# Another order of the setup in an attention and expert block on 8 cores: loads, identity casts, gates, warming matmuls, and the layout of x

## The chip, the cores and the metric

The kernel runs on the 8 cores of one Trainium2 chip. Each core works on a sequence of its own and nothing passes between cores. The metric is the device time in microseconds (us) of the slowest core.

## The reference

Each core gets x of 512 rows and 128 features and one conditioning vector c. Float32 throughout.

```python
mod = (silu(c) @ wmod).reshape(6, 1, 128)      # sa, ca, ga, sb, cb, gb
ga, gb = sign(ga) * max(|ga|, 0.25), the same for gb
h = layernorm(x) * (1 + ca) + sa
# q, k: h through a projection, rotary, gelu; v from a latent of 32; 16 heads of 8; causal softmax
x = x + ga * attention(h)
h = layernorm(x) * (1 + cb) + sb
# 16 experts, the 8 best of each row weighted, and one shared expert
x = x + gb * experts(h)
```

## The kernel before

**Tiling.** x sits in `xt` with its rows on 128 partitions, four tiles of 128 columns side by side. The work after the setup is done in two halves of 256 rows. Attention handles four heads ("a quad") at a time; a stacked product gives the queries (`q_stack`) and the keys (`k_stack`) of a quad.

**Order.** Every engine has a program written in order, with semaphores between them. The setup, up to the first stacked queries, is written out by hand. What follows comes from `work_orders()`, a list scheduler that takes a duration for each step and, in `free`, when each engine is first free.

**The setup of before, in order.**

- SP issues the loads x, `mod_sb` (c and all six blocks of wmod, 769 columns), `proj_sb` (projections and the identity), `trig_sb` (rotary tables), the mask, and the large weights.
- DVE (VectorE) computes the first layer norm (`xn`, L560), takes the first modulation from PSUM to `mods` (L570, L571), writes `hT` (L575), casts the identity to `identb` and `identr` (L577, L578), works out the gates (L581 to L588), then multiplies each projection by its rotary table (L593).
- POOL (GpSimd) clears `sel`, `vpad`, `mcol` and `ckv`, copies the identity into `sel` (L283, six casts), clears quads 1 and 2 of `k_stack` (L286), adds the two rotary parts of the queries (L290), and clears quad 3.
- ACT (ScalarE) computes silu(c) (`cs_cols`, L370), copies the gates (L377, L378), then applies the gelu twice to the queries and twice to the keys (L382 exact, L383 rounded to `qk_hi`), then the latent `ckv` (L388).
- PE (TensorE) runs warming matmuls (`keep_warm`, L782, on a buffer of zeros), the modulation (L789), the transposes of `xn` (L795), the gates (L798), the four projections (L803), the latent (L804), more warming, and the first stacked queries (L809, L810). Those wait for `qk_lo`, the difference of exact and rounded (L599).

**Names that come up later.** `mcol` holds the row maxima, cast on DVE (L651) once per quad; POOL meanwhile splits the expert weights into high and low parts (L310) and scales them (L316). `xs` is the attention output that PE turns back (L897).

## Time and profile before

| | us |
|---|---|
| median of 3 runs | 127.88 |
| the 3 runs | 126.64, 127.88, 138.08 |
| span of the profiled execution, its slowest core (core 3) | 125.1 |
| spans of the 8 cores | 123.2 to 125.1 |
| TensorE busy on core 3 | 113.9 (91% of the span) |
| VectorE, ScalarE, GpSimd busy | 91.8, 81.1, 69.5 |

The page gives the span of the profiled execution, from the first instruction to the last, and no time of its own for it. The median of the runs lies 2.8 us above that span and the fastest run 1.5 us. All three stand for what lies around the instructions, which the change doesn't touch. The 138.08 is a disturbed run and isn't used.

### The profile page before, as it was taken

How to read it: one execution, taken by the hardware profiler on the slowest of the kernel's cores; microseconds unless marked ns; L12 is line 12 of the kernel's file. 1: busy time of each engine (PE TensorE's matmuls, PEld its weight loads, DVE VectorE, ACT ScalarE, POOL GpSimd, SP SyncE). 2: the span in 40 equal slices, each digit the busy share in tenths (PEclk: the TensorE clock that was granted, in tenths of full speed). 3: DMA queues.
4: the chain of work that ended last, by engine and by line, in shares of the span. 5: the costliest groups of instructions: out<-in, count | busy, mean ns of one | idle time of the engine just before them, and what ended most of it. 6: DMA issues, size and time to landing. Idle time of an engine off the chain costs nothing.

```text
span 125.1 us, 2563 instructions; the slowest of 8 cores (123.2 to 125.1 us)
## 1 busy us (share of the span) xinstructions
PE 113.9 (91%) x856; PEld 84.6 (68%) x856; DVE 91.8 (73%) x242; ACT 81.1 (65%) x199; POOL 69.5 (56%) x109
## 2 busy tenths in 40 slices
PE   5969985899859999999999999999999999999970
PEld 2256323463646666677656688899998989999960
DVE  5778985499999866757897785437876897777751
ACT  4052039999957145677664878748659977888860
POOL 8619379997897624305050230804677785556660
PEclk9986999999997799999999999999999999999998
DMA  2999992000340000000000000000000001000001
GB/s 84 161 299 308 317 337 123 0 5 3 74 96 0 0 3 5 0 0 0 0 5 0 0 5 0 3 0 5 0 0 0 3 5 42 0 0 0 5 0 42
DMA packets 2872, 6.03 MB, mean 48 GB/s; under 512 B 395, under 2 KB 2092, under 8 KB 2476
## 3 DMA queue, kind: packets, MB, share of 16 engines
q1 hardware_dynamic: 2860, 5.88, 16.2%
q8 instruction: 7, 0.11, 0.4%
q14 instruction: 5, 0.04, 0.1%
HBM read 5.09 MB, written 0.26 MB: 43 GB/s over the span
## 4 chain that ended last, share of the span: by engine, by line
PE 59%; DVE 13%; POOL 8%; issue 7%; DMA 5%; ACT 4%; SPq 1%; POOLq 1%; DVEq 0%
PE banks L868 10%; PE banks L967 9%; PE banks L882 9%; PE banks L843 8%; DMA proj_sb<-in_proj 5%; PE banks L950 5%; PE banks L952 5%; PE banks L951 5%; DVE mx L638 3%; POOL k_stack L286 3%; DVE k_stack L618 3%; PE banks L845 2%; DVE mcol L651 1%; PE banks L853 1%; ACT q_stack L392 1%
## 5 line engine op out<-in xcount | busy, mean ns | idle before, releaser
L336 POOL TENSOR_TENSOR xt<-xt,qk 128x256 f32<-128x256 f32 x33 | 24.2, 733 | 15.0 <-ACT qk L483 13.1
L638 DVE TENSOR_REDUCE mx<-banks 128x1 f32<-128x512 f32 (+3 forms) x44 | 26.6, 638 | 6.9 <-PE banks L845 6.6
L444 ACT ACTIVATE probs<-banks 128x384 f32<-128x384 f32 (+1 forms) x48 | 23.9, 526 | 11.3 <-PE banks L868 10.7
L323 POOL TENSOR_SCALAR_AFFINE_SELECT probs<-probs 128x256 f32<-128x256 f32 x32 | 12.8, 408 | 29.1 <-ACT probs L444 29.0
L967 PE MATMUL banks<-wd_raw,hid 128*128 128x128 f32 x136 | 20.7, 278 | 0.6 <-DVE hid L731 0.5
L483 ACT ACTIVATE qk<-banks,comb 128x128 f32<-128x128 f32 x62 | 19.3, 368 | 3.0 <-PE banks L967 1.3
L722 DVE SCALAR_TENSOR_TENSOR qk<-qk,banks 128x256 f32<-128x256 f32 x34 | 14.2, 417 | 8.0 <-ACT qk L468 8.0
L868 PE MATMUL banks<-qm_stack,k_stack 128*128 128x256 f32 x96 | 19.2, 301 | 0.2
L843 PE MATMUL banks<-k_stack,q_stack 128*128 128x512 f32 (+1 forms) x44 | 19.3, 468 | 0.0
L967 PEld LDWEIGHTS banks<-wd_raw,hid 128*128 128x128 f32 x136 | 17.8, 190 | 1.2 <-DVE hid L731 0.9
L731 DVE TENSOR_TENSOR hid<-qk,banks 128x256 f32<-128x256 f32 x34 | 14.2, 419 | 3.7 <-PE banks L967 1.3
L468 ACT ACTIVATE qk<-banks 128x256 f32<-128x256 f32 x34 | 13.1, 386 | 4.7 <-PE banks L952 2.6
L868 PEld LDWEIGHTS banks<-qm_stack,k_stack 128*128 128x128 f32 x96 | 14.3, 195 | 2.8 <-issue 1.2
L882 PE MATMUL banks<-probs,vpad 128*32 128x256 f32 (+1 forms) x192 | 12.6, 353 | 0.0
L782 PE MATMUL banks<-probs 128*128 128x512 bf16 x34 | 11.1, 465 | 1.3 <-DVE probs L518 1.3
L950 PE MATMUL banks<-qk_hi,wg_hi 128*128 128x256 f32 x34 | 12.1, 356 | 0.0
L845 PE MATMUL banks<-mask_sb,identb 128*128 128x128 bf16 (+2 forms) x44 | 11.5, 262 | 0.0
L843 PEld LDWEIGHTS banks<-k_stack,q_stack 128*128 128x128 f32 x44 | 8.9, 203 | 3.1 <-DVE mx L638 1.6
L952 PE MATMUL banks<-qk_hi,wu_hi 128*128 128x256 f32 x34 | 9.6, 281 | 0.0
L950 PE MATMUL banks<-qk_hi,wu_hi 128*128 128x256 f32 x34 | 9.5, 280 | 0.0
L951 PE MATMUL banks<-qk_hi,wu_lo 128*128 128x256 f32 x34 | 9.5, 280 | 0.0
L952 PE MATMUL banks<-qk_hi,wg_hi 128*128 128x256 f32 x34 | 9.5, 280 | 0.0
(126 smaller groups left out, 211.0 us busy)
## 6 DMA issues: line engine op xcount, KB each, us to landing
wg_raw<-in_wg SPq DMA_DIRECT2D x1, 1088.0 KB, 11.0
wu_raw<-in_wu SPq DMA_DIRECT2D x1, 1088.0 KB, 13.1
wd_raw<-in_wd SPq DMA_DIRECT2D x1, 1088.0 KB, 15.3
trig_sb<-in_trig SPq DMA_DIRECT2D x1, 512.0 KB, 8.4
k_stack<-trig_sb SPq DMA_DIRECT2D x4, 128.0 KB, 2.5
mod_sb<-in_mod SPq DMA_DIRECT2D x1, 384.5 KB, 5.3
proj_sb<-in_proj SPq DMA_DIRECT2D x1, 339.0 KB, 6.8
xt<-in_x SPq DMA_DIRECT2D x1, 256.0 KB, 3.1
```

Source lines behind the costliest of these rows:

```text
L336: pool.tensor_tensor(y, y, ye[:, n % 2, :], ALU.add).then_inc(pool_sum, 1)
L444: act.activation(dst, unit_tile(u)[:, 0:dst.shape[1]], ACT.Exp, scale=SCALE).then_inc(act_units, 1)
L483: ins = act.activation(ye[:, n % 2, cols], b_y(n)[:, cols], ACT.Copy, scale=comb[:, HN * h + t, e - 1:e])
L638: v.tensor_reduce(dst, tile_.rearrange("p (a c) -> p a c", a=dst.shape[1]), AX.X, ALU.max).then_inc(dve_rows, 1)
L722: v.scalar_tensor_tensor(out=th[:, n % 2, :], in0=th[:, n % 2, :], scalar=1.0, in1=b_gu(n)[:, 0:HT], op0=ALU.add, op1=ALU.mult).then_inc(d ...
L843: mm(dst, q_stack[:, g, m * P:cols], k_stack[:, g, heads[0]:heads[-1] + 1, 0:cols], start=True, stop=False, skip_group_check=True)
L868: last = mm(unit_tile(u)[:, HT * j:HT * (j + 1) - q0], k_stack[:, g, k % LANES, block * P:(block + 1) * P], qm_stack[:, quad(h, g) % 2, q0 ...
L882: last = mm(b_attn(h)[LANE * c:LANE * (c + 1), HT * gp + q0:HT * (gp + 1)], vpad[:, j, LANES * g + c, :], probs[h][:, g % 2, c, P_AT[h][j] ...
L950: mm(dst, hi[:, e, :], h2_hi[:, cols], start=(m == 0), stop=False, skip_group_check=True)
L951: mm(dst, lo[:, e, :], h2_hi[:, cols], start=False, stop=False, skip_group_check=True)
L952: last = mm(dst, hi[:, e, :], h2_lo[:, cols], start=False, stop=True, skip_group_check=True)
L967: last = mm(b_y(n)[:, P * t:P * (t + 1)], hid[:, n % 2, P * t:P * (t + 1)], wd_gb[:, n % NF, :], start=True, stop=True)
```

## The change

- **Loads.** The columns of c and of the first two modulation blocks (`MOD_FIRST`, 257 of 769) are loaded from ACT's queue. The remaining 512 columns follow on SP's queue behind the rotary tables, with a semaphore of their own (`gate_loaded`).
- **x.** Two neighbouring rows of x go to one partition, in one piece of 1,024 bytes. `hT` is written through a reordered view of PSUM, so its columns are in the order of the rows; the turn back of `xs` reads every second column, and the stores of the result use the new order.
- **DVE.** It no longer casts the identity. The two `mods` operations of the first modulation stand ahead of the four `normed` operations. The gates (`signed_gates`) stand between the first and the second `qk_lo`.
- **ACT.** It clears `vpad`, casts the identity, and copies the second modulation to `mods`. The latent (`latents`) becomes a step of the scheduler.
- **PE.** 14 warming matmuls ahead of the modulation instead of 13, 11 behind it instead of 1, 4 behind the transposes instead of 3, and 9 instead of 8 ahead of the queries. The gates and the second modulation stand behind the projections.
- **POOL.** It clears quad 1 of `k_stack` in the first microseconds, `ckv` and `mcol` behind the six casts, and quads 2 and 3 behind the rotary addition.

The core of the diff:

```diff
@block.sync
-            sp.dma_start(xt[:, :, :], x.rearrange("(n p) e -> p n e", p=P)).then_inc(x_loaded, 16)
-            sp.dma_start(mod_sb[:, :], mod_in).then_inc(mod_loaded, 16)
+            sp.dma_start(xt[:, :, :].rearrange("p (h n) e -> p h n e", h=HALVES), x.rearrange("(h p n) e -> p h n e", p=P, n=HN)).then_inc(x_loaded, 16)
             sp.dma_start(proj_sb[:, :], proj_in).then_inc(proj_loaded, 16)
             sp.dma_start(trig_sb[:, :, :], trig).then_inc(trig_loaded, 16)
+            sp.dma_start(mod_sb[:, MOD_FIRST:MOD_COLS], mod_in[:, MOD_FIRST:MOD_COLS]).then_inc(gate_loaded, 16)
...
@block.gpsimd
             pool.memset(sel[:, :, :, :].bitcast(F32), 0.0).then_inc(pool_zero, 1)
-            pool.memset(vpad[:, :, :, :], 0.0).then_inc(pool_zero, 1)
-            pool.memset(mcol[:, :, :].bitcast(F32), 0.0).then_inc(pool_zero, 1)
-            pool.memset(ckv[:, :], 1.0).then_inc(pool_ones, 1)
+            pool.memset(k_stack[:, 1, :, :].bitcast(F32), 0.0).then_inc(pool_keys, 1)
...
-            for g in range(1, QUADS):
-                pool.memset(k_stack[:, g, :, :].bitcast(F32), 0.0).then_inc(pool_zero, 1)
-                if g == 2:
+            pool.memset(ckv[:, :], 1.0).then_inc(pool_ones, 1)
+            pool.memset(mcol[:, :, :].bitcast(F32), 0.0).then_inc(pool_zero, 1)
...
@block.scalar
+            act.dma_start(mod_sb[:, 0:MOD_FIRST], mod_in[:, 0:MOD_FIRST]).then_inc(mod_loaded, 16)
+            act.memzero(vpad[:, :, :, :].rearrange("p n h w -> p (n h w)")).then_inc(act_zero, 1)
             act.wait_ge(mod_loaded, 16)
...
+            act.wait_ge(proj_loaded, 16)
+            act.activation(identr[:, :], ident, ACT.Copy).then_inc(act_const, 1)
+            act.activation(identb[:, :], ident, ACT.Copy).then_inc(act_const, 1)
             act.wait_ge(pe_mods, 2)
+            act.activation(mods[:, 2:3], b_mod2[:, 0:1], ACT.Copy).then_inc(act_gates, 1)
+            act.activation(mods[:, 3:4], b_mod2[:, 1:2], ACT.Copy, bias=1.0).then_inc(act_gates, 1)
             act.activation(gates[:, :, :], b_gates, ACT.Copy).then_inc(act_gates, 1)
...
@block.vector
+            v.tensor_scalar(hT[:, :].rearrange("p (h q n) -> p h q n", h=HALVES, n=HN), b_hT.rearrange("p (h n q) -> p h q n", h=HALVES, n=HN),
+                            mods[:, 1:2], mods[:, 0:1], ALU.mult, ALU.add).then_inc(dve_hT, 1)
-            v.tensor_copy(identb[:, :], ident).then_inc(dve_const, 1)
-            v.tensor_copy(identr[:, :], ident).then_inc(dve_const, 1)
...
             low_part(0)
+            signed_gates()
             low_part(1)
...
@block.tensor
-            for k, m in enumerate((0, 1, 3, 4)):
+            for k, m in enumerate((0, 1)):
...
-            keep_warm(1)
+            keep_warm(11)
...
+            keep_warm(4)
...
+            pe.wait_ge(gate_loaded, 16)
+            for k, m in enumerate((3, 4)):
+                mm(b_mod2[:, k:k + 1], wmod[:, m, :], cs_cols[:, 0:1], start=True, stop=True)
...
-                        last = nc.tensor.transpose(b_even(h)[:, P * m:P * (m + 1)], xs[:, h, HT * gp + P * t:HT * gp + P * (t + 1)], ident)
+                        last = nc.tensor.transpose(b_even(h)[:, P * m:P * (m + 1)], xs[:, h, HT * gp + t:HT * (gp + 1):HN], ident)
```

**ACT, from its first instruction to the first stacked queries.** The rows of before (`mod_sb` in row 6 is the buffer that holds the size of the gates):

```order
2 L370 ACTIVATE cs_cols<-mod_sb 128x128
3 L373 ACT_TABLE_LOAD
4 L373 ACTIVATE idle<-cs_cols 128x1
5 L377 ACTIVATE gates<-banks 128x256
6 L378 ACTIVATE mod_sb<-banks 128x256
7 L382 ACTIVATE qk<-probs 128x512
8 L383 ACTIVATE qk_hi<-probs 128x512
9 L382 ACTIVATE qk<-probs 128x512
10 L383 ACTIVATE qk_hi<-probs 128x512
11 L388 ACTIVATE ckv<-banks,proj_sb 32x512
12 L392 ACTIVATE q_stack<-banks 128x512 x2
```

The rows of the changed kernel at the same place:

```order
3 L374 ACTIVATE vpad<-vpad 128x2048
4 L376 ACT_TABLE_LOAD
5 L376 ACTIVATE cs_cols<-mod_sb 128x128
6 L379 ACT_TABLE_LOAD
7 L379 ACTIVATE idle<-cs_cols 128x1
8 L382 ACTIVATE identr<-proj_sb 128x128
9 L383 ACTIVATE identb<-proj_sb 128x128
10 L386 ACTIVATE mods<-banks 128x1
11 L387 ACTIVATE mods<-banks 128x1
12 L388 ACTIVATE gates<-banks 128x256
13 L389 ACTIVATE mod_sb<-banks 128x256
14 L393 ACTIVATE qk<-probs 128x512
```

Clearing `vpad` has moved ahead of `cs_cols`, and two casts and two copies ahead of the first gelu; rows 10 to 13 wait for PE's second group of modulation products.

**PE, up to the first stacked queries.** Before:

```order
1 L782 MATMUL banks<-probs 128x512 x13
2 L789 MATMUL banks<-cs_cols,mod_sb 128x1 x4
3 L782 MATMUL banks<-probs 128x512
4 L795 MATMUL banks<-proj_sb,xn 128x128 x4
5 L798 MATMUL banks<-mod_sb,cs_cols 128x128 x2
6 L782 MATMUL banks<-probs 128x512 x3
7 L803 MATMUL banks<-hT,proj_sb 128x512 x4
8 L804 MATMUL banks<-hT,proj_sb 32x512
9 L782 MATMUL banks<-probs 128x512 x8
```

And in the changed kernel:

```order
1 L794 MATMUL banks<-probs 128x512 x14
2 L801 MATMUL banks<-cs_cols,mod_sb 128x1 x2
3 L794 MATMUL banks<-probs 128x512 x11
4 L807 MATMUL banks<-proj_sb,xn 128x128 x4
5 L794 MATMUL banks<-probs 128x512 x4
6 L812 MATMUL banks<-hT,proj_sb 128x512 x4
7 L814 MATMUL banks<-hT,proj_sb 32x512
8 L817 MATMUL banks<-cs_cols,mod_sb 128x1 x2
9 L819 MATMUL banks<-mod_sb,cs_cols 128x128 x2
10 L794 MATMUL banks<-probs 128x512 x9
```

The gates (`banks<-mod_sb,cs_cols`) stood ahead of the projections and now stand behind the latent.

**POOL, behind its first memset.** In the changed kernel the casts of the identity are followed by two small memsets, and the two large ones stand behind the rotary addition:

```order
7 L277 MEMSET k_stack 128x2048
8 L285 CAST sel<-proj_sb 128x16x8 x6
9 L287 MEMSET ckv 33x512
10 L288 MEMSET mcol 128x512
11 L291 ISA
12 L291 TENSOR_TENSOR probs<-probs 128x512
13 L293 MEMSET k_stack 128x2048 x2
```

In before the six casts were followed by two memsets of `k_stack` and only then by the addition.

## Rows read from the trace of the kernel before

**Rows 1.** The page: the span, and the granted clock in 40 slices.

```profile
span 125.1 us, 2563 instructions; the slowest of 8 cores (123.2 to 125.1 us)
PEclk9986999999997799999999999999999999999998
```

**Rows 2.** Timeline of core 3, DVE and POOL (start us, duration us, engine, line).

```profile
8.79 1.48 POOL L283 CAST sel<-proj_sb 128x128 fp32r<-128x128 f32 x6 [3.52 <-DMA proj_sb<-in_proj]
10.20 3.54 POOL L286 MEMSET k_stack<- 128x2048 f32 x2
10.66 3.17 DVE L577 CAST identb<-proj_sb 128x128 bf16<-128x128 f32 x1
14.93 2.72 DVE L593 SCALAR_TENSOR_TENSOR probs<-banks,proj_sb,trig_sb 128x512 f32<-128x512 f32 x4
16.41 1.27 POOL L290 TENSOR_TENSOR probs<-probs 128x512 f32<-128x512 f32 x1 [2.66 <-DVE probs L593]
```

**Rows 3.** Timeline of core 3, ACT.

```profile
6.58 0.31 ACT L370 ACTIVATE cs_cols<-mod_sb 128x128 f32<-128x128 f32 x1 [4.49 <-DMA mod_sb<-in_mod]
6.90 1.28 ACT L373 ACT_TABLE_LOAD   x1
10.71 0.38 ACT L377 ACTIVATE gates<-banks 128x256 f32<-128x256 f32 x1 [2.31 <-PE banks L798]
17.71 0.63 ACT L382 ACTIVATE qk<-probs 128x512 f32<-128x512 f32 x1 [6.34 <-POOL probs L290]
```

**Rows 4.** Timeline of core 3, PE; a float32 product is recorded as two passes.

```profile
1.26 4.76 PE L782 MATMUL banks<-probs 128*128 128x512 bf16 x13 [1.26 <-DVE probs L518]
6.94 1.05 PE L789 MATMUL banks<-cs_cols,mod_sb 128*128 128x1 f32 x8 [0.92 <-ACT cs_cols L370]
8.70 1.12 PE L795 MATMUL banks<-proj_sb,xn 128*128 128x128 f32 x4 [0.47 <-DMA proj_sb<-in_proj]
9.61 1.06 PE L798 MATMUL banks<-mod_sb,cs_cols 128*128 128x128 f32 x4
10.46 1.45 PE L782 MATMUL banks<-probs 128*128 128x512 bf16 x3
11.74 3.60 PE L803 MATMUL banks<-hT,proj_sb 128*128 128x512 f32 x8
15.27 1.04 PE L804 MATMUL banks<-hT,proj_sb 128*32 128x512 f32 x2
19.80 0.47 PE L809 MATMUL banks<-qk_hi,sel 128*128 128x512 f32 x1 [1.65 <-DVE qk_lo L599]
```

**Rows 5.** Core 3: DVE's layer norms and hT, PE behind mcol, all casts of mcol.

```profile
7.41 1.11 DVE L560 TENSOR_SCALAR xn<-xt,mv,rstd 128x128 f32<-128x128 f32 x4
9.93 0.81 DVE L575 TENSOR_SCALAR hT<-banks,mods 128x512 f32<-128x512 f32 x1 [1.28 <-PE banks L795]
...
37.05 0.36 PE L853 MATMUL banks<-q_stack,identr 128*128 128x256 f32 x1 [1.29 <-DVE mcol L653]
...
93.00 1.66 POOL L336 TENSOR_TENSOR xt<-xt,qk 128x256 f32<-128x256 f32 x2
93.08 0.99 DVE L560 TENSOR_SCALAR xn<-xt,mv,rstd 128x128 f32<-128x128 f32 x2 [0.23 <-POOL rstd L353]
...
L651 DVE CAST mcol<-mx x8: 165/174/1005, 29.4 to 71.3; 128x8 fp32r<-128x8 f32 x8
```

**Rows 6.** DMA issues: KB, us from issue to landing.

```profile
mod_sb<-in_mod SPq DMA_DIRECT2D x1, 384.5 KB, 5.3
proj_sb<-in_proj SPq DMA_DIRECT2D x1, 339.0 KB, 6.8
```

**Rows 7.** Spans and mean clock of two cores, and core 2's clock row.

```profile
core 2: 123.2 us, clock 0.980
core 3: 125.1 us, clock 0.970
...
PEclk9995999999999999999999999999999999999997
```

More of the change, by code:

```diff
@@ L283, in _ @@
                     pool.tensor_copy(dst, src).then_inc(pool_sel, 1)
-            for g in range(1, QUADS):
-                pool.memset(k_stack[:, g, :, :].bitcast(F32), 0.0).then_inc(pool_zero, 1)
-                if g == 2:
-                    pool.wait_ge(dve_rot, 2)
-                    pool.tensor_tensor(rot[:, 0, 0, :], rot[:, 0, 0, :], rot[:, 0, 1, :], ALU.add).then_inc(pool_rotated, 1)
+            pool.memset(ckv[:, :], 1.0).then_inc(pool_ones, 1)
+            pool.memset(mcol[:, :, :].bitcast(F32), 0.0).then_inc(pool_zero, 1)
+            pool.wait_ge(dve_rot, 2)
+            pool.tensor_tensor(rot[:, 0, 0, :], rot[:, 0, 0, :], rot[:, 0, 1, :], ALU.add).then_inc(pool_rotated, 1)
+            for g in range(2, QUADS):
+                pool.memset(k_stack[:, g, :, :].bitcast(F32), 0.0).then_inc(pool_keys, 1)
+            pool.wait_ge(act_zero, 1)
             for r in range(2):
@@ L488, in _ @@
                     queries(step[1])
+                elif step[0] == "latents":
+                    latents()
                 elif step[0] == "keys":
@@ L566, in _ @@
                 newton(range(NT), *ln1)
+            dve.wait_ge(pe_mods, 1)
+            v.tensor_copy(mods[:, 0:1], b_mod[:, 0:1]).then_inc(dve_mods, 1)
+            v.tensor_scalar(mods[:, 1:2], b_mod[:, 1:2], 1.0, None, ALU.add).then_inc(dve_mods, 1)
             normed(xt, range(NT), *ln1)
-            dve.wait_ge(pe_mods, 1)
-            v.tensor_copy(mods[:, 0:4:2], b_mod[:, 0:4:2]).then_inc(dve_mods, 1)
-            v.tensor_scalar(mods[:, 1:4:2], b_mod[:, 1:4:2], 1.0, None, ALU.add).then_inc(dve_mods, 1)
@@ L572, in _ @@
             dve.wait_ge(dve_mods, 2)
             dve.wait_ge(pe_hT, 1)
-            v.tensor_scalar(hT[:, :], b_hT, mods[:, 1:2], mods[:, 0:1], ALU.mult, ALU.add).then_inc(dve_hT, 1)
-            v.tensor_copy(identb[:, :], ident).then_inc(dve_const, 1)
-            v.tensor_copy(identr[:, :], ident).then_inc(dve_const, 1)
-            dve.wait_ge(act_gates, 2)
-            v.tensor_scalar(sign[:, :, :], gates[:, :, :], 0.0, 2.0, ALU.is_ge, ALU.mult).then_inc(dve_gates, 1)
-            v.tensor_scalar(size[:, :, :], size[:, :, :], 0.25, None, ALU.max).then_inc(dve_gates, 1)
@@ L583, in _ @@
-            dve.wait_ge(dve_gates, 2)
-            v.scalar_tensor_tensor(out=gates[:, :, :], in0=sign[:, :, :], scalar=-1.0, in1=size[:, :, :],
-                                   op0=ALU.add, op1=ALU.mult).then_inc(dve_gates, 1)
-            dve.wait_ge(dve_gates, 3)
-            v.tensor_scalar(gates[:, 1, :], gates[:, 1, :], 0.5, None, ALU.mult).then_inc(dve_gates, 1)
+            v.tensor_scalar(hT[:, :].rearrange("p (h q n) -> p h q n", h=HALVES, n=HN), b_hT.rearrange("p (h n q) -> p h q n", h=HALVES, n=HN),
+                            mods[:, 1:2], mods[:, 0:1], ALU.mult, ALU.add).then_inc(dve_hT, 1)
@@ new lines, in signed_gates @@
+            def signed_gates():
+                dve.wait_ge(act_gates, 4)
+                v.tensor_scalar(sign[:, :, :], gates[:, :, :], 0.0, 2.0, ALU.is_ge, ALU.mult).then_inc(dve_gates, 1)
+                v.tensor_scalar(size[:, :, :], size[:, :, :], 0.25, None, ALU.max).then_inc(dve_gates, 1)
+                dve.wait_ge(dve_gates, 2)
+                v.scalar_tensor_tensor(out=gates[:, :, :], in0=sign[:, :, :], scalar=-1.0, in1=size[:, :, :],
+                                       op0=ALU.add, op1=ALU.mult).then_inc(dve_gates, 1)
+                dve.wait_ge(dve_gates, 3)
+                v.tensor_scalar(gates[:, 1, :], gates[:, 1, :], 0.5, None, ALU.mult).then_inc(dve_gates, 1)
@@ L796, in _ @@
             last.then_inc(pe_hT, 1)
+            keep_warm(4)
+            pe.wait_ge(dve_hT, 1)
+            for k in range(4):
+                mm(b_rot(k), wqkv[:, k, :], hT[:, :], start=True, stop=True).then_inc(pe_proj, 1)
+            pe.wait_ge(dve_mods, 2)
+            mm(b_kv[0:DC, :], proj_sb[:, PROJ_KV:PROJ_BQK], hT[:, :], start=True, stop=True).then_inc(pe_proj, 1)
+            pe.wait_ge(gate_loaded, 16)
+            for k, m in enumerate((3, 4)):
+                mm(b_mod2[:, k:k + 1], wmod[:, m, :], cs_cols[:, 0:1], start=True, stop=True)
             for k, m in enumerate((2, 5)):
@@ L799, in _ @@
             last.then_inc(pe_mods, 1)
-            keep_warm(3)
-            pe.wait_ge(dve_hT, 1)
-            for k in range(4):
-                mm(b_rot(k), wqkv[:, k, :], hT[:, :], start=True, stop=True).then_inc(pe_proj, 1)
-            mm(b_kv[0:DC, :], proj_sb[:, PROJ_KV:PROJ_BQK], hT[:, :], start=True, stop=True).then_inc(pe_proj, 1)
-            keep_warm(8)
+            keep_warm(9)
             def parts(dst, t, g):
@@ L1090, in work_orders @@
     flat = add("sp", 5000, ("keys",), act_k)
-    pe_v = add("pe", 872, ("values",), ("pe", ("keys", 0)))
+    ckv = add("act", 660, ("latents",), ("act", ("queries", 0)))
+    pe_v = add("pe", 872, ("values",), ("pe", ("keys", 0)), ckv)
     dve_v = add("dve", 660, ("values",), pe_v)
```

42 lines of the change are left out of this document (23 added, 19 removed).

## The prediction

> **What bounds the kernel now.** I read the page first: over 125.1 us TensorE is busy almost throughout from 40 us on, and its clock is granted in full except for two dips [rows 1]. From 40 us on the change leaves the kernel's work as it is, but for the order of a few instructions and eight strided reads. So it can bring only what the first 40 us give up, and how much of that arrives at the end.
>
> Then the timeline of the setup, engine by engine, asking at each step which of its inputs came last. The first gelu starts at 17.71 [rows 3], released by POOL's rotary addition, which ran from 16.41; that waited for two of the four rotations on DVE, which began at 14.93 [rows 2]. The first projection had long been done, since PE's began at 11.74 [rows 4]. What held DVE was the cast of the identity: it began at 10.66, took 3.17 us for 128 columns, and ended at 13.83, just behind two large memsets of POOL that ended at 13.74 [rows 2]. So DVE stood behind POOL. The gates fill the 1.10 us from 13.83 to 14.93. The casts and the gates together hold the rotations back by 4.3 us, but for what PE itself needs.
>
> The Trainium skill (SBUF — State Buffer, Who interferes with whom) says that DVE and POOL share a port pair, that the instruction that issues first has it for its whole length, and that copies and casts on DVE take part in this. The 3.17 us row agrees. It also names `tensor_scalar`; that is weighed below.
>
> **The change part by part,** on core 3, the slowest.
>
> *Loads.* The last of proj's 339 KB lands at 8.66, mod's 384.5 KB at 6.6 [rows 6], so 339 KB took 2.1 us. 256 KB less ahead of proj are worth 1.6 us at that rate, and less if the queues overlap; I take proj at 7.7, between 7.1 and 8.2. Two rows of x in one piece may land x earlier by a few tenths or not at all (0 to 0.4 us); no row shows this size. I take 0, since the chain below hangs on `cs_cols` rather than on x.
>
> *ACT ahead of silu.* The load of c can land early now, but ACT first issues it (about 0.5 us, from 0.81), loads a table (1.28 us [rows 3]), clears 2,048 columns, and loads another table (1.28). No row shows a clear on ACT. Its nearest is the gelu of 512 columns, 0.63 us [rows 3]: four of them are 2.5 us, and below that POOL's 1.77 us for the same tile [rows 2]. I take 2.3, being nearer ACT's own row: `cs_cols` starts at 0.8 + 0.5 + 1.3 + 2.3 + 1.3 = 6.2 (5.7 to 6.5), where it was 6.58. Here the early load is mostly spent on the clear.
>
> *PE to hT.* Three warming matmuls took 1.45 us at half clock, 0.48 each [rows 4], so I take 0.22 to 0.24 for one at full clock. 14 of them end near 6.25, as 13 ended at 6.02 [rows 4]. The modulation is now two products, half of the 1.05 us [rows 4], so it ends at about 7.0. Eleven more end at 9.4 to 9.6. They cover the wait for xn and proj, but since PE works in order they are also what the transposes wait for. The transposes took 1.12 us for four, partly at half clock (they lie in the slices of the first dip, 6.3 to 12.5 [rows 1, 4]), so I take 0.65 at full clock: hT can start at 10.1, where it was 9.93 [rows 5]. Nothing is gained up to here. The reordered view of hT costs between 0 and, if the stride halved DVE's rate, 0.8 us; I take 0, because DVE takes one element at a time from PSUM in any case (0.81 us for 512 columns, and 2.72 for four rotations of the same length [rows 2, 5]).
>
> *Projections.* Before, three warming matmuls held them up at half clock (1.45 us). Four at full clock take 0.9 and fit under hT's 0.81. Projections start at about 11.0 instead of 11.74, a gain of 0.7, and end at 14.6 (3.60 [rows 4]); the latent at 15.6. DVE rotates as they come, and the rotary addition can run from 13.6 to 14.9. The identity casts (3.17 us on DVE) are off the path altogether: on ACT they lie under the wait for PE.
>
> *The gates, which are the new wait.* The gelus could start at 14.9, but on ACT they now stand behind four copies that wait for the second modulation and the gates, and on PE those stand behind the latent. The second modulation is two products (0.5 us); the gates took 1.06 in the dip and half of that at full clock [rows 4]. They end at 16.7. ACT's four copies follow: two of one column and two of 256 columns, which take 0.38 each [rows 3], with overlap about 1.0 us together. First gelu at 17.6 (17.1 to 17.9), where it was 17.71. So of some 3 us freed on DVE, 0.1 remains on this core. Queued behind this wait are all four gelus, and behind them both `qk_lo` and the first query product, 2.09 us behind the gelu [rows 3, 4].
>
> *Behind it.* The gates on DVE (1.10 us) stand between the two `qk_lo`. The second is needed for the first stacked key, which PE reaches about 3 us after the first query, so they are hidden; without that cover they would cost 1.1. One weight split less stands ahead of the first keys on ACT, but the latent stands there instead: below 0.1 us net. POOL gets the gates about 5 us later, but only needs them when it is done clearing, so its weight work starts about 1 us later than before. That work is not due until the experts.
>
> *Turn back.* Eight weight loads with a stride of two columns: at most 0.14 us each more, 1.1 us together; I take 0, as the weight load lies under a matmul.
>
> *On other cores.* The cores differ in the clock: core 3 has two dips and takes 125.1, core 2 one and takes 123.2 [rows 1, 7]. A dip in the setup halves PE's rate where PE waits anyway, and most of its cost is hidden. A dip at 37.5 to 44 us, where PE sets the pace, isn't (the two slices with a 7 [rows 1]). Ahead of it PE waits 1.29 us for a cast of mcol [rows 5], and that wait is not removed.
>
> *Sum.* 0.1 at the gelu, 0.1 at the keys, and 0.1 to 0.2 for a setup that depends less on when mod lands: 0.3 to 0.4 us off the slowest core's span, 124.7. Its distance to the median of the runs is 2.8 us: **127.5 us**, own range 126.4 to 128.4, which takes in both ends of the costs above. The difference of 0.3% is no change as far as this kernel's measurement can tell (about 2%, 2.6 us).
>
> **The rivals.**
>
> *A, slower: POOL's run blocks the layer norm.* The cast of mcol took up to 1.005 us where it mostly takes 0.174, and a layer norm operation at 93.08, started while a POOL addition was running, shows two in 0.99 us, against four in 1.11 when POOL was idle [rows 5]. So `normed` can be blocked too. Before, POOL's casts began at 8.79, behind the last of `normed` (7.41 to 8.52). Now proj lands near 7.7 and `normed` begins at about 7.65, behind two mods operations of one column (0.17 at most, as the shortest cast of mcol, and overlapping). If POOL is first, it runs six casts and two memsets without a break (1.48 us, and twice 0.44, a quarter of the 1.77 per large memset [rows 2]), until 10.1. Nothing shows DVE admitted between POOL instructions in a row: the identity cast waited for both memsets. `normed` would then end at 11.2 and hT start at 11.4, not 10.1: 1.3 us more, **128.8 us**. It decides from the point where proj lands ahead of `normed` on the slowest core. For it speaks that 7.1 to 8.2 lies on both sides of 7.65; against it that DVE's operations overlap and may keep the port once they have it.
>
> The skill's rule (same page and section), "Whoever issues first gets the shared pair for the whole instruction", gives just this result if POOL is first, and none if DVE is.
>
> *B, faster: the dips go.* More warming keeps PE busy from 1.3 to 16.7, so no dip falls in the setup. If PE's wait for the mcol cast moves so that no core dips at 39 either, the slowest core is like core 2, 123.2 [rows 7], less 0.4: 122.8 and 2.8 is **125.6 us**. Against it: eight cores must all be spared, and the wait for the mcol cast stays.
>
> *C, slower: a cast of mcol meets POOL's weight work earlier.* POOL's work comes 1 us later and in another order. One more cast that waits for a whole POOL instruction costs up to 1.8 instead of 0.17 us, on DVE, which sets the pace between 26 and 38 us: up to 1.6, typically 1.0, **128.5 us**.
>
> *D: the warming doesn't do what it says.* The dip falls in the projections. The digits 8 and 6 of the first dip, in slices of 3.13 us, are 1.3 to 1.9 us of lost clock [rows 1], which the projections would take longer: with 1.6, 129.1 us.
>
> **How the numbers follow.** Forecast 0.45, A 0.20, B 0.14, C 0.10, D 0.04, and 0.07 for what I haven't seen. The likeliest gives 127.5. Faster by over 2% is below 125.3: half of B and a little of the rest, 0.09. Slower by over 2% is above 130.4: A with C or D together, 0.07. The range takes most of B and all of A, C and D singly: 125.4 to 129.5.
>
> **What would show it.** In the changed profile: `cs_cols` near 6.2; full clock from 5 to 17 us; `normed` in 1.1 us (against A, where it takes over 2); the rotary addition done by 15 while ACT still waits for PE until 16.7; the first gelu at 17.6; the first query product at 19.7. The forecast is wrong if the gelu starts before 16.5, if `normed` is blocked, or if the cores' spans shrink by more than the shift at the first query, which would be the clock or the casts of mcol.

## The result, and the profile after

The changed kernel took **137.57 us** (median of 6 runs, 137.3 to 137.68) where the one before took 127.24 in the same measurement: a ratio of **1.081, with an interval of 1.075 to 1.087**. The forecast was 127.5, between 125.4 and 129.5. It missed by 10 us, on the other side of the 2% bound.

The page of the profiled execution, which took 137.5 us (of before: [rows 1]):

```profile
span 135.8 us, 2597 instructions; the slowest of 8 cores (124.3 to 135.8 us)
PE 129.0 (95%) x871; PEld 95.7 (71%) x871; DVE 90.2 (66%) x240; ACT 85.1 (63%) x205; POOL 67.9 (50%) x108
PEclk9999988888888888888888888888888888888886
```

The clock row says it at once. The forecast expected it to lose its dips to half clock. It lost them on this core, but from the sixth slice on it reads 8 to the end. Spans and mean clock by core (of before: [rows 7]):

```profile
core 0: 135.3 us, clock 0.835
core 1: 135.8 us, clock 0.830
...
core 5: 135.4 us, clock 0.830
core 6: 126.4 us, clock 0.986
core 7: 124.3 us, clock 0.992
```

Six cores at 0.83 take 135 to 136 us. The two at 0.99 execute the same instructions in 124.3 and 126.4. So the 11.5 us between cores 1 and 7 are hardly the schedule. Core 1 in stretches (the stretch and its length, busy time of PE, PEld, DVE, ACT and POOL with the number of instructions, then the granted clock, DMA share and GB/s), and below it core 7:

```profile
15.50:16.00 0.50, 0.50 (x3) 0.10 (x2) 0.43 (x1) 0.00 (x0) 0.50 (x2) 1.00 0.76 244
16.00:16.50 0.50, 0.50 (x3) 0.03 (x1) 0.47 (x2) 0.00 (x0) 0.50 (x1) 0.89 1.17 418
16.50:17.00 0.50, 0.50 (x5) 0.50 (x5) 0.50 (x1) 0.00 (x0) 0.50 (x1) 0.81 0.83 296
...
60.00:80.00 20.00, 20.00 (x169) 13.63 (x162) 14.54 (x50) 11.62 (x26) 4.17 (x10) 0.81 0.01 2
```

```profile
16.00:16.50 0.50, 0.50 (x6) 0.50 (x7) 0.44 (x1) 0.00 (x0) 0.50 (x1) 1.00 1.04 400
...
60.00:80.00 20.00, 20.00 (x205) 14.39 (x208) 14.98 (x52) 14.49 (x34) 5.55 (x14) 1.00 0.01 2
```

On core 1 the granted clock ("the grant") goes from 1.00 to 0.81 between 16.0 and 16.5, with every engine but ACT at work, and is 0.81 in all later stretches. From 60 to 80 us, where PE never stops, it completes 169 matmuls where core 7 completes 205. Such a stretch is on neither of the two levels (1.2 and 2.4 GHz): it is 0.81 of the upper one. The mean matmul of one group in that stretch is 327 ns on core 1 and 294 on core 7, which is less of a difference than the counts show:

```profile
L884 PE MATMUL banks<-qm_stack,k_stack 128*128 128x256 f32 (+1 forms) x38 | 8.5, 327 | 0.0
```

```profile
L884 PE MATMUL banks<-qm_stack,k_stack 128*128 128x256 f32 (+1 forms) x41 | 8.1, 294 | 0.0
```

Over the 6 executions, 20 of the 24 pairs of cores (0 and 1, 2 and 3, 4 and 5, 6 and 7) had this stretch, always both cores of a pair, and at least two pairs each time. For reading the rest: most kernels here, the one before too, have now and then a run that such a pair or a late dip lengthens, and the ratios leave those runs out where enough others remain; of the changed kernel every run had such pairs, so they stay in.

The Trainium skill (TensorE: Matmul & The Clock Gate, Seeing it yourself) has this level: a peak-current limiter that takes the clock to 13/16 while the load lasts, once three cores of a die run dense matmuls. 13/16 is 0.8125, and the 0.81 of the rows agrees. The Trainium skill says that the whole die is taken; here the rows show pairs, and in core 1's run one die had a pair with it and a pair without. The measurement decides: pairs.

**The schedule** can be read on core 7, which kept its clock (of before: [rows 2 to 5]). ACT, then PE, DVE and POOL:

```profile
2.56 1.91 ACT L374 ACTIVATE vpad<-vpad 128x2048 uint32<-128x2048 uint32 x1
5.78 0.31 ACT L376 ACTIVATE cs_cols<-mod_sb 128x128 f32<-128x128 f32 x1
17.03 0.17 ACT L386 ACTIVATE mods<-banks 128x1 f32<-128x1 f32 x1 [9.03 <-PE banks L819]
17.67 0.65 ACT L393 ACTIVATE qk<-probs 128x512 f32<-128x512 f32 x1
```

```profile
1.26 5.66 PE L794 MATMUL banks<-probs 128*128 128x512 bf16 x14 [1.26 <-DVE probs L531]
11.22 3.70 PE L812 MATMUL banks<-hT,proj_sb 128*128 128x512 f32 x8
16.30 0.69 PE L819 MATMUL banks<-mod_sb,cs_cols 128*128 128x128 f32 x4
19.78 0.47 PE L825 MATMUL banks<-qk_hi,sel 128*128 128x512 f32 x1 [0.85 <-DVE qk_lo L610]
```

```profile
4.43 0.87 DVE L550 BATCH_NORM_STATS2 stats<-xt 128x6 f32<-128x128 f32 x4 [1.09 <-DMA xt<-in_x]
6.80 1.48 POOL L285 CAST sel<-proj_sb 128x128 fp32r<-128x128 f32 x6 [2.46 <-DMA proj_sb<-in_proj]
8.12 1.74 DVE L573 TENSOR_SCALAR xn<-xt,mv,rstd 128x128 f32<-128x128 f32 x4
32.43 1.83 POOL L314 TENSOR_TENSOR wg_lo<-wg_raw,wg_hi 128x768 fp32r<-128x768 f32 x1 [0.78 <-ACT wg_hi L446]
32.54 1.75 DVE L663 CAST mcol<-mx 128x8 fp32r<-128x8 f32 x1
```

The gelu starts at 17.67 (forecast 17.6) and the first query product at 19.78 (19.7), after ACT waited 9.03 us for the gate products, as the forecast had it. Two things cost more: the layer norms took 1.74 us where they took 1.11, with POOL's run beside them, and a cast of mcol took 1.75 us, inside POOL's weight work. PE waits 1.5 us for `mcol` on this core, against 1.29 before [rows 5].

### The profile page after: what moved, and what is told of

The parts are those of the page before. It is cut to its first block, busy times and chain, and to the rows that moved or that the text cites. A ratio compares the mean times of both kernels' runs of the same rounds, so it can differ in the third digit from the quotient of the medians.

```text
span 135.8 us, 2597 instructions; the slowest of 8 cores (124.3 to 135.8 us)
## 1 busy us (share of the span) xinstructions
PE 129.0 (95%) x871; PEld 95.7 (71%) x871; DVE 90.2 (66%) x240; ACT 85.1 (63%) x205; POOL 67.9 (50%) x108
## 4 chain that ended last, share of the span: by engine, by line
PE 82%; DVE 9%; ACT 3%; issue 2%; POOLq 1%; POOL 1%; DVEq 0%
PE banks L983 13%; PE banks L884 10%; PE banks L898 10%; PE banks L859 7%; PE banks L794 7%; PE banks L966 7%; PE banks L968 7%; PE banks L967 7%; DVE mx L650 3%; PE banks L812 3%; PE banks L861 2%; DVE k_stack L630 1%; DVE mcol L663 1%; PE banks L869 1%; PE banks L825 1%
## 5 line engine op out<-in xcount | busy, mean ns | idle before, releaser
L455 ACT ACTIVATE probs<-banks 128x384 f32<-128x384 f32 (+1 forms) x48 | 23.8, 525 | 15.6 <-PE banks L884 15.3
L983 PE MATMUL banks<-wd_raw,hid 128*128 128x128 f32 x136 | 23.8, 310 | 0.4 <-DVE hid L743 0.4
L983 PEld LDWEIGHTS banks<-wd_raw,hid 128*128 128x128 f32 x136 | 20.8, 222 | 0.6 <-DVE hid L743 0.6
L859 PE MATMUL banks<-k_stack,q_stack 128*128 128x512 f32 (+1 forms) x44 | 20.7, 499 | 0.0
L884 PE MATMUL banks<-qm_stack,k_stack 128*128 128x256 f32 x96 | 20.7, 322 | 0.0
L884 PEld LDWEIGHTS banks<-qm_stack,k_stack 128*128 128x128 f32 x96 | 16.2, 223 | 2.9 <-ACT probs L455 1.7
L794 PE MATMUL banks<-probs 128*128 128x512 bf16 x49 | 15.8, 474 | 1.3 <-DVE probs L531 1.3
L898 PE MATMUL banks<-probs,vpad 128*32 128x256 f32 (+1 forms) x192 | 14.5, 399 | 0.0
L966 PE MATMUL banks<-qk_hi,wg_hi 128*128 128x256 f32 x34 | 13.2, 388 | 0.0
L861 PE MATMUL banks<-mask_sb,identb 128*128 128x128 bf16 (+2 forms) x44 | 12.2, 278 | 0.0
L794 PEld LDWEIGHTS banks<-probs 128*128 128x128 bf16 x49 | 5.4, 119 | 8.2 <-issue 5.6
L968 PE MATMUL banks<-qk_hi,wg_hi 128*128 128x256 f32 x34 | 10.4, 304 | 0.0
L966 PE MATMUL banks<-qk_hi,wu_hi 128*128 128x256 f32 x34 | 10.3, 304 | 0.0
```

What stands on the lines that cost most here:

```text
L455: act.activation(dst, unit_tile(u)[:, 0:dst.shape[1]], ACT.Exp, scale=SCALE).then_inc(act_units, 1)
L794: mm(dst, warm[:, 0:P], warm, start=True, stop=True)
L859: mm(dst, q_stack[:, g, m * P:cols], k_stack[:, g, heads[0]:heads[-1] + 1, 0:cols], start=True, stop=False, skip_group_check=True)
L884: last = mm(unit_tile(u)[:, HT * j:HT * (j + 1) - q0], k_stack[:, g, k % LANES, block * P:(block + 1) * P], qm_stack[:, quad(h, g) % 2, q0 ...
L898: last = mm(b_attn(h)[LANE * c:LANE * (c + 1), HT * gp + q0:HT * (gp + 1)], vpad[:, j, LANES * g + c, :], probs[h][:, g % 2, c, P_AT[h][j] ...
L966: mm(dst, hi[:, e, :], h2_hi[:, cols], start=(m == 0), stop=False, skip_group_check=True)
```

## The experiments

Chips differ, as the last three groups show. So kernels are compared within one group, which ran on one chip with the kernel before beside it. The medians are those of all runs. "Pairs" counts pairs of cores with a mean clock below 0.84.

```
group  kernel                 median (runs)  ratio to before [interval]  pairs
1      changed                137.57 (6)     1.081 [1.075, 1.087]        20 of 24
2      a_warm_before          129.91 (4)     1.021 [1.012, 1.029]         1 of 16
2      b_warm_after           127.13 (10)    1.001 [0.997, 1.005]         0 of 40
2      a_eleven_to_one        129.07 (12)    1.014 [1.010, 1.019]         5 of 48
2      a_eleven_to_six        137.12 (6)     (all with a pair)           10 of 24
3      a_four_to_none         137.32 (6)     1.082 [1.073, 1.091]        18 of 24
3      a_gates_ahead          133.05 (4)     1.035 [1.026, 1.043]         1 of 16
3      a_clears_ahead         132.45 (5)     (not given)                  2 of 20
3      b_warm_casts           126.66 (10)    0.996 [0.992, 0.999]         1 of 40
4      a_loads_before         127.62 (10)    1.007 [1.003, 1.010]         1 of 40
4      a_clears_behind_hT     137.18 (6)     (not given)                  5 of 24
4      a_nine_to_none         128.93 (4)     1.014 [1.007, 1.022]         1 of 16
4      a_loads_gates_before   128.15 (10)    1.010 [1.006, 1.014]         0 of 40
5      after_again (changed)  137.44 (4)     1.083 [1.079, 1.087]        15 of 16
5      a_nine_again           138.77 (4)     1.092 [1.089, 1.096]        16 of 16
5      a_loads_again          137.23 (5)     (all with a pair)            9 of 20
5      a_pool_before          136.03 (4)     (not given)                  2 of 16
6      after_third (changed)  127.60 (5)     1.009 [1.005, 1.012]         0 of 20
6      a_loads_gates_again    128.21 (4)     1.013 [1.010, 1.016]         0 of 16
```

The kernel before was at 126.7, 126.8, 127.0, 126.9 and 126.7 us in groups 2 to 6, with one pair below 0.84 in 65 runs. In group 1, where the changed kernel was first measured, one of its 6 runs took 138.08.

### Group 2: warming alone, reordering alone

Theory W: the longer warming brings the fall. Theory R: the rest of the new order does.

```
a_warm_before:    keep_warm 14/11/4/9 -> 13/1/3/8 in the changed kernel
b_warm_after:     keep_warm 13/1/3/8 -> 14/11/4/9 in the kernel before
a_eleven_to_one:  keep_warm(11) -> keep_warm(1) in the changed kernel
a_eleven_to_six:  keep_warm(11) -> keep_warm(6) in the changed kernel
```

> The changed kernel with the warming counts of the kernel before (13, 1, 3 and 8 instead of 14, 11, 4 and 9), everything else as changed. Theory W (the extra warming keeps all eight cores at full clock in the setup, and that is what brings the granted clock down to 0.81 from 16 us to the end): the 0.81 stretch is gone or falls in few executions, a half-clock dip is back between 8 and 13 us, and the time is 126 to 128 us. Theory R (the rest of the new order, for instance projections that start while more transfers run, brings it down): 0.81 from about 16 us as before, 136 to 138 us.

> The kernel before with nothing changed but the warming counts (14, 11, 4 and 9 instead of 13, 1, 3 and 8). Theory W: the granted clock falls to 0.81 from some 16 us on in most executions, 136 to 139 us. Theory R: no stretch at 0.81, 126 to 129 us (the eleven matmuls, 2.4 us at full clock, can delay the transposes by some 1 us).

> The changed kernel with 1 warming matmul instead of 11 behind the modulation, the other counts as changed. If the ten matmuls alone decide (theory W in its narrow form): no stretch at 0.81, 126 to 128 us. If the small additions (14 for 13, 4 for 3, 9 for 8) are enough, or theory R holds: 136 to 138 us.

> The changed kernel with 6 warming matmuls instead of 11 behind the modulation: half the dose. Theory W with a dose: fewer executions or fewer cores at 0.81 than the changed kernel, which had it in six of six, or a later start of the stretch; a time between 127 and 137 us. Theory R: 136 to 138 us as with 11.

All four on one chip. The order of before with the full warming had no pair at 0.81 in 40, so W alone fails. The changed order went from 1 in 16 to 5 in 48 to 10 in 24 as the warming grew, so R alone fails too, and within the changed order more warming came with more falls. How strong this is can't be said exactly: in the order of the record, the first four runs of a_eleven_to_one all had a pair at 0.81 and only one of the later eight did, so part of the step to a_eleven_to_six can lie in the time of the run.

The order without the warming isn't free either. Core 5 of a_warm_before, its clock row and its projections:

```profile
PEclk9995599999997799999999999999999999999999
12.09 5.61 PE L812 MATMUL banks<-hT,proj_sb 128*128 128x512 f32 x8
```

The dip to half clock, from some 9.3 to 16 us, takes in most of the projections: 5.61 us for what takes 3.70. That is rival D of the forecast, at the upper end of its size (1.3 to 1.9). The kernel is 2.1% slower than the one before.

### Group 3: a break, the gate products, POOL's clears, a better kernel

```
a_four_to_none:  -keep_warm(4)
a_gates_ahead:   mods 3, 4 and gate products back ahead of keep_warm(4); all of mod by ScalarE's queue
a_clears_ahead:  POOL's k_stack[2], [3] clears moved ahead of pool.wait_ge(dve_rot, 2)
b_warm_casts:    b_warm_after, and both identity casts moved from DVE to ACT
```

> The changed kernel without the 4 warming matmuls between the transposes of x and the projections, so that TensorE stands idle for about 0.9 us after 10.9 us. Theory 1 (the grant falls to 0.81 only where TensorE has been busy without a break since the start): the break ends it, no core has a stretch at 0.81, time 126 to 129 us, with a dip to half clock possible in the projections. Theory 2 (the fall comes from what the other engines and the memory do together with TensorE at 15 to 18 us, the warming ahead of it does not matter): still 137 us. Theory 3 (the more cores at full clock together, the likelier): between, part of the runs at 137.

> The changed kernel with all of mod loaded by ScalarE's queue and the products for mods 3 and 4 and the gates ahead of the projections again, as before the change; the warming stays at 14/11/4/9. If the two float32 products with their weights, run right behind the projections while POOL clears k_stack and DVE rotates, bring the fall to 0.81 at 16 us, it is gone: 126.5 to 128.5 us. If the order on TensorE has nothing to do with it: 137 us.

> The changed kernel with POOL's two clears of k_stack put ahead of its rotary add (into its idle time from 9.8 to 14.7 us) instead of behind it. If the clears beside the latent and gate products tip the grant at 16 us, the fall is gone and the time is 126.5 to 128.5 us; if not, it stays at 137 us.

> The kernel before with the warming of the change (14/11/4/9) and the two identity casts on ScalarE; order of loads, of TensorE and of POOL as before. The DVE stall of 3.2 us beside POOL's clear is gone, but ScalarE's casts stand ahead of the gates, at 8 to 10 us, in its idle time. If only the casts and the warming were needed for the gain: 125.5 to 127.5 us, first gelu at 17.0 to 17.6. If the casts on ScalarE are what tips the grant: 136 to 138 us.

With a break of 0.98 us in PE's work ahead of the projections 18 of 24 pairs still fell. Theory 1 of that run is refuted. The changed kernel didn't run beside it at that time, so whether the break made the fall rarer or more frequent isn't known.

The next two showed few pairs, but they also moved the cores apart (projections start between 12.2 and 15.8 us, and 10.6 and 16.2), so they don't settle the cause. In a_gates_ahead it is the load of all of mod by ACT's queue: the statistics of x start between 5.24 and 7.77 us. Core 6 of a_clears_ahead, DVE and POOL, shows what moved them there:

```profile
8.95 0.52 POOL L287 MEMSET ckv<- 33x512 f32 x1
9.07 5.00 DVE L573 TENSOR_SCALAR xn<-xt,mv,rstd 128x128 f32<-128x128 f32 x4
9.41 0.52 POOL L288 MEMSET mcol<- 128x512 f32 x1
9.88 3.54 POOL L291 MEMSET k_stack<- 128x2048 f32 x2
```

The four layer norms take 5.00 us, from 9.07, inside the first of these memsets, to 14.07, behind the last. One of the four alone took 4.43 us, where no memset takes more than 1.8. That is the mechanism of rival A, at three times its price: DVE wasn't let in between POOL's instructions. On core 4 of the same run the four started at 8.05, beside POOL's casts and ahead of its memsets, and took 1.10 us. In the changed kernel proper POOL's run is short at this point, so only a part of it occurs (1.74).

b_warm_casts is the best kernel here: 0.996 [0.992, 0.999]. Its core 5:

```profile
8.03 0.29 ACT L376 ACTIVATE identr<-proj_sb 128x128 fp32r<-128x128 f32 x1
9.46 3.54 POOL L286 MEMSET k_stack<- 128x2048 f32 x2
12.03 1.12 DVE L582 TENSOR_SCALAR mod_sb<-gates 128x256 f32<-128x256 f32 x1 [0.25 <-ACT mod_sb L382]
13.98 2.72 DVE L594 SCALAR_TENSOR_TENSOR probs<-banks,proj_sb,trig_sb 128x512 f32<-128x512 f32 x4
16.77 0.63 ACT L386 ACTIVATE qk<-probs 128x512 f32<-128x512 f32 x1 [4.77 <-POOL probs L290]
```

The cast takes 0.29 us on ACT where it took 3.17 on DVE [rows 2]. The first gelu starts at 16.77 on this core, the earliest of the eight (16.77 to 17.97); in the changed kernel it is 17.67 to 18.52. But the casts have no part in that: in b_warm_after, where they are still on DVE, the first gelu starts between 16.74 and 18.00. Its core 0 has:

```profile
11.16 1.69 DVE L577 CAST identb<-proj_sb 128x128 bf16<-128x128 f32 x1
13.96 2.72 DVE L593 SCALAR_TENSOR_TENSOR probs<-banks,proj_sb,trig_sb 128x512 f32<-128x512 f32 x4
```

The cast began later in POOL's memsets there, which ended at 12.77, and held DVE for 1.69 us only. The rotations started at 13.96. With the casts on ACT they start at 13.98, since the first gate operation is held by the same memsets (1.12 us). So the earlier gelu isn't owed to the casts. What they are worth at the end isn't known either: b_warm_after, at 1.001 [0.997, 1.005], ran on another chip. One of the 10 runs of b_warm_casts had a pair at 0.83, too, and took 137.51.

### Group 4: loads, clears, late warming

```
a_loads_before:        SP loads x, mod (whole), proj, trig, ...; none by ScalarE's queue
a_clears_behind_hT:    as a_clears_ahead, with pool.wait_ge(dve_hT, 1) ahead of the clears
a_nine_to_none:        -keep_warm(9)
a_loads_gates_before:  a_loads_before, and mods 3, 4 and gate products ahead of keep_warm(4)
```

> The changed kernel with the loads of before: x, then all of mod, proj and trig on SP's queue, none on ScalarE's; everything else as changed. If the order of the loads (x landing at 4.2 to 5.4 us, the silu columns at 5.8) brings the cores into the fall to 0.81 at 16 us: the fall is rare and the time is 127 to 129 us. If the loads have nothing to do with it: 137 us. The shift of cs_cols to 6.3 to 6.7 us costs at most 0.3 us by itself.

> The changed kernel with POOL's two clears of k_stack run right behind hT (about 10.5 to 14 us) and its rotary add behind them, as before the change, instead of the clears behind the add at 16 us. Unlike the version with the clears right behind the casts, VectorE's normed operations are out of their way. If the clears beside the latent and gate products tip the grant, the fall is gone and the time is 126.5 to 128.5 us; if not, 137 us.

> The changed kernel without the 9 warming matmuls behind the gate products, so that TensorE stands idle from about 17 to 19.8 us. The fall to 0.81 begins at 15.8 to 16.5 us, ahead of them, so both theories on its cause leave it where it is. If a break lets the grant rise again, the stretch at 0.81 ends there and the time is 126 to 130 us; if the level, once fallen, stays whatever TensorE does, it is 137 us, and with a dip to half clock added up to 139.

> The changed kernel with the loads of before and the products for mods 3 and 4 and the gates ahead of the projections again; the casts on ScalarE, the clear of vpad on ScalarE, POOL's order, two rows of x to a partition and the warming as changed. If the place of the gate products matters for the fall to 0.81: 126.5 to 128.5 us here, beside 137 for the one with only the loads put back. If it is POOL's order or the clears that matter: both at 137.

Read alone, this group says that the loads and even the nine late matmuls cause the fall. The second can't be: the fall begins at 16.0, and in that kernel nothing is different until 16.8. The changed kernel hadn't run on this chip, so it had to be set beside them. One thing the group does show: with POOL's two clears ahead of its rotary addition and the layer norms not blocked (1.11 to 1.96 us in the profiled run), five of the six runs of a_clears_behind_hT fell, each on one pair. So the clears beside the gate products aren't needed for the fall.

The group also shows how little an earlier first query is worth by itself. With loads and gates back in place it starts at 17.0 to 18.6 us on the eight cores of a_loads_gates_before, where it starts at 19.3 to 20.5 in the changed kernel at full clock (after_third, group 6). Yet the kernel isn't faster than a_loads_before: 1.010 [1.006, 1.014] and 1.007 [1.003, 1.010]. Its PE waits for DVE's row maxima instead: 1.1 us for `mx` on each core and 1.0 to 2.3 for `mcol`, where after_third has none to speak of for `mx` and 0.9 to 1.4 for `mcol`.

### Group 5: the changed kernel beside them

```
after_again:    the changed kernel
a_nine_again:   a_nine_to_none
a_loads_again:  a_loads_before
a_pool_before:  vpad, mcol, ckv cleared on POOL ahead of its casts, k_stack[1], [2] ahead of its rotary add
```

> The changed kernel once more, on the same chip as the next three. If the fall to 0.81 belongs to the kernel, about 137.5 us and most pairs of cores at 0.83; if it belonged to the chip of the first measurement, 127 to 129 us in most runs.

> The changed kernel without the 9 warming matmuls behind the gate products, beside the changed kernel on one chip. If these 9 take part in the fall (it came in one run of 4 without them): 128 to 130 us, with a dip to half clock in the first query products. If the fall is all decided by 16 us, ahead of them: 137 us.

> The changed kernel with the loads of before, beside the changed kernel on one chip. If the order of the loads makes the difference (the silu columns no longer at 5.8 us on every core, so the cores of a pair start their projections further apart): 127 to 129 us in most runs. If the chip made it: 137 us.

> The changed kernel with the clears of before: vpad, mcol and ckv on POOL ahead of its casts, two parts of k_stack ahead of its rotary add, one behind, none on ScalarE; loads, casts and TensorE as changed. The silu columns then come when mod lands, not when ScalarE's clear ends. If cores in step, which that clear brings about, are what makes the fall frequent: rare, 128 to 132 us (POOL's clears may hold up the normed operations by 1 to 3 us). If the warming and the loads suffice: 137 us or more.

On this chip the version without the nine matmuls fell in 16 pairs of 16, and the loads of before brought it from 15 of 16 to 9 of 20. So much of group 4's low numbers came with its chip or its hour: a conclusion on the nine matmuls from them alone would have been wrong. In a_nine_again PE also stands idle in the fallen stretch. Core 0:

```profile
18.00:19.00 1.00, 0.00 (x0) 0.00 (x0) 0.00 (x0) 1.00 (x3) 1.00 (x3) 0.81 0.80 331
19.00:20.00 1.00, 0.00 (x0) 0.00 (x0) 0.61 (x2) 1.00 (x3) 0.16 (x3) 0.53 0.29 122
20.00:21.00 1.00, 0.78 (x2) 0.71 (x3) 0.93 (x5) 0.32 (x1) 0.00 (x0) 0.50 0.00 0
...
24.00:40.00 16.00, 15.22 (x67) 9.28 (x67) 13.57 (x27) 14.07 (x28) 11.77 (x9) 0.77 0.15 34
```

Some 2.8 us without work (17.4 to 20.2) don't bring 1.00 back. The grant goes on to 0.50, the lower level, and returns to 0.81 at some 25 us; the kernel took 1.3 us more than the changed one.

a_pool_before had few pairs, with the same blemish as a_clears_ahead: its layer norms took 3.48 us on core 3, beside the clears. Its two runs without a pair at 0.81 took 130.48 and 131.16.

### Group 6: the same kernel at full clock

```
after_third:          the changed kernel
a_loads_gates_again:  a_loads_gates_before
```

> The changed kernel, as the measure of how readily this chip falls to 0.81: 137 to 138 us, nearly all pairs of cores, as on the two chips before.

> The changed kernel with the loads of before and the products for mods 3 and 4 and the gates ahead of the projections, on the same chip as the changed kernel. If loads and gate products are what, beside the warming, brings the fall: rare here, 127.6 to 129.6 us as on the other chip, at most one pair in a run. If the clears and casts moved to ScalarE, POOL's order or the rows of x do it: 137 us and most pairs.

The expectation of after_third failed, and that is the most telling result. The page of after_third, then two of its spans:

```profile
span 125.0 us, 2597 instructions; the slowest of 8 cores (123.9 to 125.0 us)
PE 115.1 (92%) x871; PEld 84.1 (67%) x871; DVE 89.6 (72%) x240; ACT 84.4 (68%) x205; POOL 67.9 (54%) x108
PEclk9999999999999999999999999999999999999998
```

```profile
core 4: 125.0 us, clock 0.996
...
core 6: 123.9 us, clock 1.000
```

The same instructions (x871, x240, x205, x108) and the same 67.9 us of POOL, but 115.1 us of PE instead of 129.0: 127.6 us, 0.9% over the kernel before. On this chip, the one of group 3, where the version without the four matmuls had 18 of 24 pairs, the changed kernel itself now had none in 20. So it seems that even one chip isn't constant over time. That rests on two kernels which differ by four matmuls: that leaving them out makes the fall more frequent isn't excluded. a_loads_gates_again had no pair either, in 16, which says nothing beside 0 of 20.

### What the pairs have in common

In the profiles in which some pairs fell and others didn't, and which have the changed order up to the projections, this is how far apart the two cores of a pair start their projections (PE's first product with hT), in us:

```
                 0 and 1    2 and 3    4 and 5    6 and 7
changed          0.38 fell  0.17 fell  0.35 fell  0.70
a_four_to_none   0.83       0.62 fell  1.01       0.17 fell
a_eleven_to_six  0.88       0.12 fell  0.96       0.32
a_eleven_to_one  1.18       0.19 fell  1.37       0.28
a_loads_again    1.35       0.15 fell  0.59       0.17 fell
```

The nine that fell are 0.12 to 0.62 apart, the eleven others 0.28 to 1.37. This fits a limit that two cores in step reach together. It is a correlation in five executions and no more: in after_third no pair fell though one was 0.04 apart, in a_nine_to_none none though two were 0.06 and 0.12 apart, and in a_nine_again a pair 1.02 apart fell. `cs_cols` starts at 5.77 to 5.79 on all eight cores of the changed kernel, since it waits for ACT's own clear and table load instead of a load from memory. This may bring cores into step, and would explain the halving in a_loads_again. It was not tested by itself, and one thing speaks against it: in the profiled run of before, where `cs_cols` starts anywhere from 5.88 to 8.16, the pairs' projections are 0.84, 0.05, 0.53 and 0.37 apart, hardly more than in the changed kernel, and none fell. So being in step isn't enough.

## Why the prediction was wrong

*The step that failed* is in "B, faster: the dips go", and in what the sum leaves out: it has no term for a clock below full while PE is busy. More warming was to keep PE busy from 1.3 to 16.7 us, "so no dip falls in the setup", and the sign of it was "full clock from 5 to 17 us". In the setup the dips did go, on all eight cores. But the forecast reckoned with full clock and half clock only, and took a busy PE as enough for the first. On the chip of the first measurement 0.81 came at 16 us and made 137.57, which is 10 us over the 127.60 that the same kernel took without it, on another chip. No rival had it; it fell under the 0.07 for what I hadn't seen. Two places could have told. One of the three runs before took 138.08, 8% above the others, with the same instructions. And the section of the Trainium skill named above describes the level; it should have been a rival, at some 138 us by that run.

*Sum of the schedule*: 0.3 to 0.4 us faster forecast, and 127.5. At full clock the kernel is at 127.60, but 0.9% [0.5, 1.2] slower than the one beside it: about 1.1 us. The direction of this term was wrong, too, and that 127.60 lies beside 127.5 is luck. The forecast started from a median of three runs, 127.88, and so put 2.8 us between span and time; in the profiled executions of the changed kernel it is 1.7 (137.5 and 135.8; 126.73 and 125.0), and the kernel before took 126.7 to 127.0 in the medians of 65 runs. With 1.7 the same sum gives 126.4.

Where the 1.1 us lie can be read on cores without a dip. From the first query product to the end they take 104.5 to 104.6 us in after_third and 103.7 to 103.8 in b_warm_casts. So some 0.75 us lie behind the first query, where the forecast had below 0.1 and, from 40 us on, nothing. PE's wait for `mcol` is no part of it: 1.2 to 1.4 us on these cores, where b_warm_casts has 1.3. The eight weight loads of the turn back, which read every second column, took 0.209 us each instead of 0.139, 0.56 us together; that was taken as 0, as hidden under a matmul. The product behind each four started only 0.04 to 0.08 us later (core 2, beside core 6 of b_warm_casts), so most of it was hidden, as said. The rest is open.

- *ACT ahead of silu*: `cs_cols` at 6.2, measured 5.78. The clear took 1.91 us instead of 2.3. The gain isn't used: the 14 warming matmuls end at 6.92 on core 7 (6.25 forecast). Up to 5.9 us they start 0.43 us apart there, where the eleven behind the modulation take 0.23 each.
- *Loads*: proj lands earlier, as said, and somewhat more so (POOL's casts start at 6.7 to 7.5 instead of 8.79; 7.7 was forecast). x was taken to land no later; its statistics start at 4.43 on core 7 and 5.36 on core 1, against 3.90 on core 3 before. This is a miss of 0.5 to 1.5 us, and it delays the layer norms on core 1 to 9.15. The load on ACT's queue does it and not the two rows to a partition: with the same layout and all loads on SP's queue (a_loads_before) the statistics start at 3.5 to 4.0.
- *Layer norms, rival A*: proj landed ahead of them on all eight cores, which was its condition. It happened in part, 1.31 to 1.99 us on seven cores of eight: x came so late that they met only the end of POOL's run. Its price in full stands in a_clears_ahead: 5.00.
- *Projections, gates and gelu*: 11.22, 17.67 and 19.78 measured on core 7, for 11.0, 17.6 and 19.7. Right, including that the gates are the new wait.
- *Rival C*: the long cast came on all cores, 1.39 to 1.78 us, where the longest was 1.005 [rows 5]. It was given 0.10, because its place in a new order couldn't be seen; it should have been more likely than not, as POOL's weight additions of 1.8 us fill that stretch. But its price was wrong as well: PE waited 1.5 us for mcol in all on core 7, and less on every other core, against 1.29 before. That is at most 0.2 and not 1.0.
- *Rival B's time*, 125.6, came as no kernel's median. b_warm_after and b_warm_casts have no dip in the setup in their profiled runs, and took 127.1 and 126.7: one or two cores of eight have a dip between 30 and 45 us, and the slowest core sets the time.
- *Rival D*: showed in a_warm_before, where the warming is missing.

*What is open*: which property of the changed order, together with the warming, makes the fall frequent. The loads took it from 15 of 16 to 9 of 20 on one chip. On another, 14/6/4/9 warming matmuls had 10 of 24 and 13/1/3/8 had 1 of 16. It comes with a short break, without the nine late matmuls, and with the clears moved ahead. The remaining parts were only tried in versions that also blocked the layer norms, or on chips at a time when the fall was rare. Why a chip does it at one time and not at another isn't known.

## What to carry to other kernels

Read the clock row of every core, and take one odd run among the runs before as a state that the kernel can enter, which a change may turn into the rule. Warming matmuls may have a price: in the changed order more of them came with more falls to 0.81, in the order of before with none. Use as many as remove the dips, and look on several chips whether a level between the two appears. When an effect depends on the chip, put the changed kernel itself beside each variant on the same chip in the same measurement. Before moving an operation off an engine, look at what the next one in its place will wait for: with the casts off DVE, its next operation met the same memsets of POOL. And an earlier start is worth little where another engine sets the pace behind it.

## What the runs showed of the hardware

- A granted clock of 0.81 that begins at 15.3 to 16.6 us, on pairs of cores, and is held to the end of a kernel of 135 us. It stretches the kernel by 8%, as PE's share of the path is large (82% on core 1).
- An idle PE of 2.8 us didn't end it (a_nine_again, core 0): the grant went to 0.50 and came back to 0.81.
- The same instructions took 137.4 us on one chip and 127.6 on another.
- DVE's layer norm (`tensor_scalar` between tiles of SBUF) took 5.00 us for four beside memsets of POOL, against 1.11 alone; one of them 4.43.
- A weight load of 128 columns took 0.209 us with every second column read, against 0.139.
- In the first 6 us warming matmuls of 512 columns start 0.43 us apart (changed kernel, core 7) though the clock row grants 1.00 there.
- A clear of 2,048 columns took 1.91 us on ACT; on POOL [rows 2] shows two in 3.54.
